# GpSimd copies a group's ten gather indices itself, and a group's local ends come in one transfer

## The diff under test

SP no longer issues the index load (but for the very first group). GpSimd, after the ten gathers of a group, copies the next group's ten columns from the table in SBUF to the other half of `si`, and waits for that copy before the next gathers. The two transfers of local ends become one, over all 128 partitions, in which the five rows of a half are one run of 1,280 bytes for each partition. SP still waits for the same join before it loads.

```diff
     def rows_of_nodes(self, sp, u, par):
-        for i in range(2):
-            lo = self.column(u, i, 0)
-            rows = self.tables["local"][lo:lo + PAIRS] if isinstance(u, int) else self.tables["local"][ds(lo, PAIRS)]
-            sp.dma_start(self.drow[i * WIN:(i + 1) * WIN, par], rows[None].to_broadcast([WIN, PAIRS, P])
-                         ).then_inc(self.s_dr[par], 16)
+        rows = self.tables["local"][self.columns(u)].rearrange("(i q) e -> i (q e)", i=2)
+        sp.dma_start(self.drow[:, par].rearrange("p q e -> p (q e)"),
+                     rows[:, None].to_broadcast([2, WIN, PAIRS * P])).then_inc(self.s_dr[par], 16)
...
             def load_next(u, par):
-                loads.index(sp, u + 1, 1 - par)
                 loads.rows_of_nodes(sp, u + 1, 1 - par)
...
             def stage(u, par, half2, has_a, has_c):
                 if not has_a:
                     return
-                wait_alone(pool, s_index[par], half2 * 16 + 16, s_ppassed)
+                if isinstance(u, int) and u == 0:
+                    wait_alone(pool, s_index[0], 16, s_ppassed)
+                else:
+                    wait_alone(pool, s_taken, u, s_ppassed)
...
+                if not is_last(u):
+
+                    if has_c:
+                        wait_alone(pool, s_ee, u * PAIRS, s_ppassed)
+                    nc.gpsimd.tensor_copy(si[:, 1 - par], group(k["src_col"], u + 1)).then_inc(s_taken, 1)
...
-                v.wait_ge(s_dr[par], use * 32)
+                v.wait_ge(s_dr[par], use * 16)
```

More of the change, by code:

```diff
@@ L198, in column, with columns @@
         return u * G + i * PAIRS + p
+    def columns(self, u):
+        return slice(u * G, (u + 1) * G) if isinstance(u, int) else ds(u * G, G)
     def tile_of(self, sp, u, i, p):
@@ L205, in rows_of_nodes @@
     def rows_of_nodes(self, sp, u, par):
-        for i in range(2):
-            lo = self.column(u, i, 0)
-            rows = self.tables["local"][lo:lo + PAIRS] if isinstance(u, int) else self.tables["local"][ds(lo, PAIRS)]
-            sp.dma_start(self.drow[i * WIN:(i + 1) * WIN, par], rows[None].to_broadcast([WIN, PAIRS, P])
-                         ).then_inc(self.s_dr[par], 16)
+        rows = self.tables["local"][self.columns(u)].rearrange("(i q) e -> i (q e)", i=2)
+        sp.dma_start(self.drow[:, par].rearrange("p q e -> p (q e)"),
+                     rows[:, None].to_broadcast([2, WIN, PAIRS * P])).then_inc(self.s_dr[par], 16)
     def index(self, sp, u, par):
-        col = slice(u * G, (u + 1) * G) if isinstance(u, int) else ds(u * G, G)
-        sp.dma_start(self.si[:, par], self.k["src_col"][:, col]).then_inc(self.s_index[par], 16)
+        sp.dma_start(self.si[:, par], self.k["src_col"][:, self.columns(u)]).then_inc(self.s_index[par], 16)
     def features(self, sp, u, par, p):
@@ L782, in edge_pass @@
                              "expw", "seg", "hotT", "weighted", "sums", "res", "maxBack", "maxcol"))
+        s_taken = sem("taken")
         s_tpassed, s_ppassed, s_apassed, s_odd = sem("tpassed"), sem("ppassed"), sem("apassed"), sem("oddQueries")
```

## What the kernel has to compute

```python
def _tconv(x, src, dst, edge_attr, Wq, bq, Wk, bk, Wv, bv, We, Ws, bs):
    q = (x @ Wq + bq).reshape(n, H, C)          # n = 3125, H = 4, C = 64
    k = (x @ Wk + bk).reshape(n, H, C)
    v = (x @ Wv + bv).reshape(n, H, C)
    e = (edge_attr @ We).reshape(-1, H, C)      # edge_attr: 50000 x 194
    kj = k[src] + e
    vj = v[src] + e
    logits = jnp.einsum('ehc,ehc->eh', q[dst], kj) / np.sqrt(C)
    m = jax.lax.stop_gradient(jax.ops.segment_max(logits, dst, num_segments=n))
    ex = jnp.exp(logits - m[dst])
    denom = jax.ops.segment_sum(ex, dst, num_segments=n)
    a = ex / (denom[dst] + 1e-16)
    agg = jax.ops.segment_sum(vj * a[:, :, None], dst, num_segments=n)
    return agg.reshape(n, H * C) + x @ Ws + bs
```

## The kernel as it stood

| | |
|---|---|
| time, median of 3 runs | 2205.55 us (2205.21 to 2211.45) |
| the profiled execution's own time | 2207.72 us |
| its span | 2206.0 us |
| busy over the span: TensorE, VectorE, ScalarE, GpSimd | 88%, 72%, 61%, 54% |
| granted TensorE clock, 400 to 800 us | 1.00 of full speed |
| issues per pass and group | 1 index, 2 local ends, 10 features, 5 stores (SP); 10 gathers (GpSimd) |
| waits of SP's own queue, 400 to 800 us | none listed |

### Its profile

One profiled execution on the slowest core, in us unless ns is written; L12 is line 12 of the kernel. 1 busy time (PEld: TensorE's weight loads), 2 busy tenths in 40 slices (PEclk: granted clock), 3 DMA queues, 4 the chain that ended last, 5 costly groups with the idle time before them and its releaser, 6 DMA issues. The chain is left out here.

```text
span 2206.0 us, 51506 instructions
## 1 busy us (share of the span) xinstructions
PE 1932.2 (88%) x9019; PEld 1179.8 (53%) x9020; DVE 1580.0 (72%) x2649; ACT 1343.8 (61%) x4751; POOL 1191.2 (54%) x1203
## 2 busy tenths in 40 slices
PE   5889999999999999498999999999999964399896
PEld 2346655555555555244565555555555544266654
DVE  7668888888888888565888888888888866522221
ACT  1228888887888887222588888888888853121111
POOL 3255655565656556243666556566555534255554
PEclk9999999999999999699999999999999975599998
DMA  5668888888888888665888888888888858523332
GB/s 174 172 195 251 256 255 250 249 251 246 257 249 255 250 246 252 204 193 174 259 246 252 249 254 254 253 253 257 252 251 257 246 180 279 175 44 54 52 53 32
DMA packets 344313, 470.45 MB, mean 213 GB/s; under 512 B 66427, under 2 KB 278883, under 8 KB 344262
## 3 DMA queue, kind: packets, MB, share of 16 engines
q0 software_dynamic: 85440, 230.94, 38.8%
q1 hardware_dynamic: 257982, 238.12, 34.5%
q10 hardware_dynamic: 840, 0.83, 0.1%
HBM read 393.44 MB, written 94.25 MB: 221 GB/s over the span
## 5 line engine op out<-in xcount | busy, mean ns | idle before, releaser
L872 POOL DMA_INDIRECT e_work<-kv_table,e_si x880 | 901.5, 1024 | 600.5 <-PE e_ps_s L929 310.5
L902 PE MATMUL e_ps_e<-e_we,e_ft 112*128 112x256 f32 x3520 | 883.7, 394 | 68.0 <-DMA e_ft<-in_ft 43.4
L982 ACT ACTIVATE e_work<-e_work 128x64 f32<-128x64 f32 x3440 | 868.1, 335 | 11.3
L902 PEld LDWEIGHTS e_ps_e<-e_we,e_ft 112*128 112x128 f32 x3520 | 638.0, 191 | 289.7 <-issue 155.2
L1040 DVE TENSOR_TENSOR e_work<-e_work,e_ps_e 128x1024 f32<-128x1024 f32 x440 | 534.0, 1214 | 47.5 <-DMA e_work<-kv_table,e_si 45.7
L1051 DVE TENSOR_TENSOR e_prod<-e_work,e_ps_q 128x512 f32<-128x512 f32 x440 | 297.9, 677 | 94.7 <-issue 93.5
L914 PE MATMUL e_ps_q<-q,e_hotT 64*128 x880 | 307.2, 429 | 15.7 <-issue 13.9
L1000 ACT COPY e_q_odd<-q 64x256 f32 x440 | 176.7, 402 | 223.8 <-issue 193.2
L917 PE MATMUL e_ps_q<-e_q_odd,e_hotT 64*128 64x256 f32 x880 | 307.5, 430 | 0.0
L1058 DVE TENSOR_REDUCE e_lg<-e_prod 128x8 f32<-128x512 f32 x440 | 299.3, 680 | 3.0
L929 PE MATMUL e_ps_s<-e_work,e_seg 128*64 128x264 f32 x1760 | 296.6, 418 | 1.7 <-issue 1.7
(11 more groups left out here) (268 smaller groups left out, 1452.7 us busy)
## 6 DMA issues: line engine op xcount, KB each, us to landing
e_ft<-in_ft SPq DMA_DIRECT2D x880, 112.0 KB
partials<-e_res SPq DMA_DIRECT2D x440, 132.0 KB
e_drow<-local_dst SPq DMA_DIRECT2D x176, 80.0 KB
e_work<-kv_table,e_si POOLq DMA_INDIRECT x880
kv_table<-first_outs SPq DMA_DIRECT2D x25, 256.0 KB
kv_table<-middle_outs SPq DMA_DIRECT2D x25, 256.0 KB
w<-in_w1x SPq DMA_DIRECT2D x8, 512.0 KB, 7.8
w<-in_w2x SPq DMA_DIRECT2D x8, 512.0 KB, 8.0
```

What stands on the lines that cost most here:

```text
L872: nc.gpsimd.indirect_dma_start(work[:, par, i, p, KAT:SLOT], None, tables["kv"], bass.IndirectOffsetOnAxis(si[:, par, g:g + 1], 0), bounds ...
L902: mm = nc.tensor.matmul(ps_e[:, pair_slot(par, p), i], ft[:, par, i, p, c], we[:, c], start=(c == 0), stop=(c == 1))
L982: mul = nc.scalar.activation(row[:, h * HW:h * HW + C], row[:, VAT + h * C:VAT + (h + 1) * C], ACT.Copy, scale=row[:, h * HW + C:(h + 1) * ...
```

## Timing with the edit

Run time went up by 3.2%.

The kernel became slower: 2277.08 us (median of 4 runs, 2267.62 to 2288.66) against 2207.83 us (4 runs) of before, a ratio of 1.0315 with a 95% interval of 1.0264 to 1.0366. The forecast was 2146 us. The profiled execution of after took 2276.15 us, its span is 2274.4 us.

The account below looks back on a forecast made before the run. SP was taken to bound the edge passes at 17.15 us a group, then TensorE at about 16.3. At 16.45 us, 0.7 us saved over some 86 groups gave 60 us: 2146 us, 8 times in 10 between 2118 and 2180.

Parts of the forecast that it names:

- SP bounds the group, TensorE follows: Edge passes: SP's issues fill all 17.15 us between index issues; TensorE is busy 16.26 us of each group.
- TensorE's idle time ends with SP's transfers: Edge passes: TensorE, busy 379.19 of 400 us, has its idle time end when SP's transfers do.
- The index issue is 0.76 us of SP's group, the second issue 0.6: SP's queue, edge passes: dropping the index issue and one local-ends issue leaves SP some 15.8 us a group.
- 16.45 us a group, 60 us saved: Edge passes: 0.7 us saved a group over some 86 groups, with TensorE keeping part of its idle time.
- VectorE's wait for local ends goes away: Edge passes: local ends start 0.76 us earlier as one issue, covering most of VectorE's 1.4 us wait for each.
- The way to slower: GpSimd's copy exceeds its slack, 5 us a group against 3.5; gathers 1.5 us late, near 2335 us; slower 0.04.
- if the joined one costs what one did: SP's queue: condition for saving one of two local-ends issues, about 0.6 us a group.

## Afterwards

### Why the prediction was wrong

**The main cause.** The joined transfer of local ends has an outermost dimension of 2 in its source, and the DMA engines carry it two or so packets at a time in place of up to 13: a group's 128 packets of 1,280 bytes took 5.4 us from first to last, before 2.3 us. Gathers land late behind it: from a pair's second gather to its last semaphore update passed 5.94 us, before 4.67, and the last four of its 32 updates took 1.29 us, before 0.47. VectorE waited 57.7 us for them between 400 and 800 us, before 5.8 us, and TensorE 24.8 us for VectorE's join, before 4.1. With the joined transfer as the only change the kernel took 2260.5 us against 2207.8. With the whole change, but the source's outermost dimension made 4 and then 16 by copies of the rows in DRAM, it took 2225.0 and 2171.7 us, against 2277.1 with 2. The packets of 4 bytes on SP's queue go by the same numbers: the counts fit 2, 4 and 16 for a joined transfer, and 16 for each of the two of before. By the Trainium skill, page "DMA: Bandwidth & Descriptors", section "Rules for kernel authors", an outermost dimension below 16 confines a whole transfer to at most that many engines. These runs agree, by those counts of 2, 4 and 16 and by the times.

**How large it had to be**, an estimate from rows of before and after: the DMA engines were busy 0.86 of 17.15 us a group, 14.7 us each in the mean, of which the local ends made 128 x 67 ns over 16, or 0.5 us. On two engines the same packets are 64 x 66 ns, or 4.2 us each. That gives 18.4 us for these two in a group that was to last 16.4; measured were 17.9 and 17.7 us. This arithmetic is argued only: the trace doesn't name the engine of a packet, and records that overlap count twice in such a load. On four engines it gives 16.3 us, a full load without overload, and the kernel with 4 had 17.2 us a group: so late arrivals seem to cost before an engine is full.

**"SP bounds the group, TensorE follows": right.** (That TensorE's idle time ends with SP's transfers was read too broadly: its wait for features was 11.1 of its 20.8 idle us between 400 and 800 us.) With GpSimd's copy and the two transfers of before, SP was rid of the index issue alone, and the kernel took 2172.1 us, 36 us less. TensorE was then busy 390.6 of 400 us, before 379.2.

**"The index issue is 0.76 us of SP's group, the second issue 0.6": the second held only for a transfer that is spread out.** The joined issue and the way to the first feature issue took 1.87 us where the two of before took 2.01, so in the kernel after joining freed 0.14 us of SP. With an outermost dimension of 16 it took 1.48 us, so 0.5 us was freed, but the kernel was no faster than with the copy and the two transfers of before (2171.7 against 2172.1 us). SP then waited 9.5 us between 400 and 800 us, with TensorE busy 390.7: TensorE held the pace, and the second issue was worth nothing more.

**"16.45 us a group, 60 us saved": too much, even without the fault.** The two kernels without it (the copy with the two transfers of before, and the whole change with an outermost dimension of 16) had 16.5 to 16.6 us a group and saved 36 us. In the profiled execution of the first of them the shorter groups make up 48 us, by 42 groups of each pass, and the span shortened by 42; the rest was given back outside the steady groups, and wasn't traced further.

**"VectorE's wait for local ends goes away": right, and worth nothing.** It fell from 30.5 to 1.3 us between 400 and 800 us, while the wait for gathers rose by 52 us.

**The way to slower was named wrongly.** It was to be GpSimd's copy, by shared access with VectorE. The copy took 0.20 us and put the next gather off by about 1 us a group, inside the 3.5 us that GpSimd waited for TensorE anyway, and by itself the move to GpSimd was a gain of 36 us. On top of a joined transfer it was none (2277.1 us with it, 2260.5 without), and why stays open.

**The step that failed** is "if the joined one costs what one did". It priced the joined transfer by SP's time to issue it and put the time on the DMA engines at nothing; these came in only by their mean share of 0.86, which doesn't tell how one transfer is spread over them. The runs showed 5.4 us from a group's first packet to its last in place of 2.3, and 53 us lost by joining alone.

### What to carry to other kernels

Before two transfers are joined, write down the outermost dimension of both sides: a broadcast written as 2 x 64 rows isn't the same load as 64 rows twice, though bytes, packets and issues say it is as good or better. Price a transfer in two places, at the queue that issues it and on the DMA engines that carry it. Where those are near 0.9 busy in the mean, a few microseconds more on a few of them can come out as someone else's wait, here that of the gathers.

### What the runs showed of the hardware

The mean share of busy DMA engines didn't tell the good kernel from the bad: 0.90 with an outermost dimension of 16 (2171.7 us) and 0.89 with 2 (2277.1 us). The rate did, 261 against 242 GB/s, but it only follows the pace. What pointed to the cause were the packets in flight, the 4-byte packets (2, 4 or 16 for a transfer, as its outermost dimension) and the updates of the gathers' semaphores, whose last four came late. The loads of features show the same: the last four of a pair's 32 updates took 2.03 us in the mean after, before 0.52. With an outermost dimension of 2 up to 4 packets stood in the records at once, and with 4 up to 7, so a packet's record can overlap the next one's; that an engine works on two at a time is one reading, which these runs don't settle.
